# Value products and row sums of attention in 128x32 column tiles

**Profile.** One profiled execution on the slowest core, in us unless ns is written; L12 is line 12 of the kernel. 1 busy time (PEld: TensorE's weight loads), 2 busy tenths in 40 slices (PEclk: granted clock), 3 DMA queues, 4 the chain that ended last, 5 costly groups with the idle time before them and its releaser, 6 DMA issues.

```text
span 2027.5 us, 32923 instructions; the slowest of 8 cores (1999.0 to 2027.5 us)
## 1 busy us (share of the span) xinstructions
PE 1702.7 (84%) x10298; PEld 702.2 (35%) x10298; DVE 1012.5 (50%) x1334; ACT 1356.3 (67%) x1484; POOL 220.9 (11%) x186
## 2 busy tenths in 40 slices
PE   4668789658888998999999898999998989977787
PEld 1224333223333333333333333333333333333443
DVE  6245433157999545435435535435544345266542
ACT  2334354759999878787787876778877767752432
POOL 2223351111112000000000000000000000000100
PEclk9789877779999999999999998999998999989888
DMA  9667665787788421122141111123322111030000
GB/s 209 188 175 213 217 200 173 250 268 253 248 266 264 164 76 56 55 66 66 55 149 55 66 56 65 56 66 103 134 77 66 55 65 46 21 94 0 21 11 21
DMA packets 70062, 237.70 MB, mean 117 GB/s; under 512 B 6480, under 2 KB 33232, under 8 KB 59216
## 3 DMA queue, kind: packets, MB, share of 16 engines
q1 hardware_dynamic: 47792, 162.09, 24.7%
q0 software_dynamic: 22112, 73.51, 12.7%
HBM read 208.40 MB, written 35.65 MB: 120 GB/s over the span
## 4 chain that ended last, share of the span: by engine, by line
PE 50%; ACT 14%; DVE 9%; SPq 9%; DMA 7%; issue 6%; DVEq 4%; POOL 1%; ACTq 1%; POOLq 0%
PE PS L861 11%; ACT Et L984 10%; PE PS L779 8%; PE PS L808 8%; PE PS L797 7%; PE PS L895 7%; SPq L275 6%; PE PS L551 2%; PE PS L832 2%; DMA h<-w2T 2%; DMA b2b<-b2r 2%; ACT h L957 1%; DMA wq_b<-wqE 1%; DVE hm L1113 1%; DVE q2s L1109 1%
## 5 line engine op out<-in xcount | busy, mean ns | idle before, releaser
L984 ACT ACTIVATE Et<-PS,negG 128x1024 bf16<-128x1024 f32 x1024 | 1067.8, 1136 | 285.2 <-PE PS L782 195.3
L779 PE MATMUL PS<-Qp,Kp 64*128 64x512 bf16 x1024 | 393.3, 387 | 92.9 <-ACT Et L984 63.2
L782 PE MATMUL PS<-Qp,Kp 64*128 64x512 bf16 x1024 | 398.9, 393 | 0.0
L797 PE MATMUL PS<-Et,Vp 64*128 64x512 bf16 x1024 | 318.4, 392 | 61.8 <-DVEq L1014 49.7
L800 PE MATMUL PS<-Et,Vp 64*128 64x512 bf16 x1024 | 321.3, 397 | 0.0
L811 PE MATMUL PS<-Et,Vp 64*128 64x512 bf16 x1024 | 314.8, 394 | 0.0
L808 PE MATMUL PS<-Et,Vp 64*128 64x512 bf16 x1024 | 310.3, 388 | 0.3
L861 PE MATMUL PS<-w1q,q1f 128*128 128x512 fp8e4 x1024 | 255.8, 388 | 21.3 <-DVE q1f L1159 21.3
L1165 DVE SCALAR_TENSOR_TENSOR h<-PS,c1o,b1b 128x512 f32<-128x512 f32 x128 | 96.0, 750 | 322.9 <-PE PS L861 321.7
L895 PE MATMUL PS<-w2q,q2f 128*128 128x512 fp8e4 x1024 | 242.5, 384 | 1.6 <-ACT q2f L999 1.6
L779 PEld LDWEIGHTS PS<-Qp,Kp 64*128 64x128 bf16 x1024 | 95.9, 94 | 380.2 <-issue 346.2
(11 more groups left out here) (132 smaller groups left out, 1871.0 us busy)
## 6 DMA issues: line engine op xcount, KB each, us to landing
Vp<-vscr SPq DMA_DIRECT2D x32, 1536.0 KB, 8.4
Kp<-kscr SPq DMA_DIRECT2D x32, 1024.0 KB, 5.9
h<-w2T POOLq DMA_DIRECT2D x64, 512.0 KB, 5.6
xs<-x_tm SPq DMA_DIRECT2D x32, 512.0 KB, 11.4
w1a<-w1T SPq DMA_DIRECT2D x16, 1024.0 KB, 14.9
h<-w1T POOLq DMA_DIRECT2D x32, 512.0 KB, 5.6
vscr<-vst SPq DMA_DIRECT2D x64, 192.0 KB, 3.5
kscr<-kcs SPq DMA_DIRECT2D x64, 128.0 KB
```

The costliest lines, as they stand in the source:

```text
L779: e.matmul(Sp[it % 2][:, 0:512], K[0:64, j * 128:(j + 1) * 128], Q[0:64, :], start=True, stop=True, tile_position=(0, 0), skip_group_check ...
L782: e.matmul(Sp[it % 2][:, 512:1024], K[64:128, j * 128:(j + 1) * 128], Q[64:128, :], start=True, stop=True, tile_position=(64, 0), skip_gro ...
L797: e.matmul(cA, vA(b % 2, j, slice(0, 64)), E[0:64, 0:512], start=(j == 0), stop=False, tile_position=(0, 0), skip_group_check=True)
L984: e.activation(Et[it % NE][:], Sp[it % 2], AF.Exp, bias=negG[:, m:m + 1], scale=SCALE).then_inc(SM["aEX"], 1)
```

**Old kernel.**

- time, median of 3 runs: 2017.32 us (2016.34 to 2023.71)
- the profiled execution: 2029.04 us
- its span on the slowest core (core 4): 2027.5 us
- TensorE matmul busy (PE): 1702.7 us, 84%
- ScalarE busy (ACT): 1356.3 us, 67%
- VectorE busy (DVE): 1012.5 us, 50%
- chain that ended last, largest shares: PE 50%, ACT 14%, DVE 9%, SyncE's queue 9%
- share of PE busy, 800 to 1800 us, per 100 us: 89% to 95%
- share of ACT busy, 500 to 700 us: 95%, 90%

**Reference program.**

```python
q = (x @ Wq.T).reshape(B, S, H, hd)            # k, v likewise; q and k are rotated
scores = jnp.einsum('bhqd,bhkd->bhqk', q, k) / math.sqrt(hd)
attn = jax.nn.softmax(scores, axis=-1)
ctx = jnp.einsum('bhqk,bhkd->bhqd', attn, v)
x = x + ctx.reshape(B, S, D) @ Wo.T            # attention of layernorm(x)
x = x + bitlinear(gelu(bitlinear(layernorm(x), w1, b1)), w2, b2)
```

**Patch.** The products use all 128 keys of a tile as rows and 32 output columns at a time. Four matmuls at column positions 0, 32, 64 and 96 give the values of both heads of one key tile (`values`); four more with a 128x32 tile of ones give the row sums of two key tiles (`sums`). V is stored without ones, 128 columns instead of 192, and ScalarE copies it out of PSUM in one operation instead of two. In qb 1 to 3 both scores of a step are issued first, then values, sums, and the side matmuls. `ctx_copy` makes two copies of 128 partitions instead of four of 64; afterwards it adds the partial sums of the two key-tile parities by four copies of 32 partitions and an addition.

```diff
-    vscr = nc.dram_tensor("vscr", [NP, 128, NKT, VW], BF16).ap()
+    vscr = nc.dram_tensor("vscr", [NP, 128, NKT, 128], BF16).ap()
...
-                dst = vst[tb % 2][:, 4 * hf:4 * hf + 4, i, :]
-                src = bank(2 + v % 2).rearrange("p (m d) -> p m d", d=128)
-                e.activation(dst[:, :, 0:64], src[:, :, 0:64], AF.Copy)
-                e.activation(dst[:, :, 128:192], src[:, :, 64:128], AF.Copy
-                             ).then_inc(SM["aVE"], 1)
+                e.activation(vst[tb % 2][:, 4 * hf:4 * hf + 4, i, :],
+                             bank(2 + v % 2).rearrange(
+                                 "p (m d) -> p m d", d=128),
+                             AF.Copy).then_inc(SM["aVE"], 1)
...
-            def av_first(it):
+            def values(it):
                 b, j = divmod(it, NKT)
                 E = Et[it % NE]
                 if j == 0:
...
                     if b >= 1:
                         e.wait_ge(SM["vEV"], b)
                 e.wait_ge(SM["aEX"], it + 1)
-                if it >= 1:
-                    e.wait_ge(SM["pAV"], av_done[0])
-                e.matmul(cA, vA(b % 2, j, slice(0, 64)), E[0:64, 0:512],
-                         start=(j == 0), stop=False, tile_position=(0, 0),
-                         skip_group_check=True)
-                e.matmul(cB, vB(b % 2, j, slice(64, 128)), E[64:128, 512:1024],
-                         start=(j == 0), stop=False, tile_position=(64, 0),
-                         skip_group_check=True).then_inc(SM["pAVa"], 1)
-
-            def av_second(it):
...
+                for r in range(4):
+                    e.matmul(cV[32 * r:32 * r + 32, :],
+                             Vp[b % 2][:, j, 32 * r:32 * r + 32],
+                             E[:, 512 * (r // 2):512 * (r // 2) + 512],
+                             start=(j == 0), stop=(j == NKT - 1),
+                             tile_position=(0, 32 * r), skip_group_check=True)
+
+            def sums(it):
+                j = it % NKT
+                for r in range(4):
+                    E = Et[(it + r % 2) % NE]
+                    mm = e.matmul(cD[32 * r:32 * r + 32, :], ones_b[:],
+                                  E[:, 512 * (r // 2):512 * (r // 2) + 512],
+                                  start=(j == 0), stop=(j == NKT - 2),
+                                  tile_position=(0, 32 * r),
+                                  skip_group_check=True)
+                    if r >= 2:
+                        mm.then_inc(SM["pAV"], 1)
...
-                score(2 * p + 1)
...
-                for it in its:
-                    av_first(it)
-                    av_begun[0] = it + 1
-                for _ in range(PLAN.burst[qb][ls]):
-                    next(units)
-                if 2 * p + 2 < NIT:
-                    score(2 * p + 2)
-                for it in its:
-                    av_second(it)
...
-                if qb >= 1:
-                    for _ in range(PLAN.ops[qb][ls]):
-                        next(units)
...
+                if qb == 0:
+                    if p == 0:
+                        score(0)
+                    score(2 * p + 1)
+                    for it in its:
+                        values(it)
+                    score(2 * p + 2)
+                    if ls == STEPS - 1:
+                        score(2 * p + 3)
+                    for it in its[::2]:
+                        sums(it)
...
+                else:
+                    if p > STEPS:
+                        score(2 * p)
+                        score(2 * p + 1)
+                    for it in its:
+                        values(it)
+                    for it in its[::2]:
+                        sums(it)
+                    for _ in range(PLAN.burst[qb][ls] + PLAN.ops[qb][ls]):
                         next(units)
...
                 e.wait_ge(SM["pAV"], NKT * (b + 1))
                 e.drain()
-                e.tensor_copy(Dn[0:64, :], cA[64:128, :])
-                e.tensor_copy(Dn[64:128, :], cB[0:64, :])
-                e.tensor_copy(Cn[0:64, :], cA[0:64, :])
-                e.tensor_copy(Cn[64:128, :], cB[64:128, :])
+                e.tensor_copy(Dn[:], cD)
+                e.tensor_copy(Cn[:], cV)
                 e.drain().then_inc(SM["vEV"], 1)
+                for r in range(4):
+                    o = r ^ 1
+                    e.tensor_copy(Tn[32 * r:32 * r + 32, :],
+                                  Dn[32 * o:32 * o + 32, :])
+                e.drain()
+                e.tensor_tensor(Dn[:], Dn[:], Tn[:], ALU.add)
+                e.drain()
```

More of the change, by code:

```diff
@@ L32 @@
 NY = 5
-VW = 192
 STEPS = NP * NKT // 2
@@ L141, in build_nc @@
             "dKS5",
[1 row of a table removed]
-            "dK0", "dK1", "dV0", "dV1", "pSC", "aEX", "pAVa", "pAV", "vEV", "vCTX",
[1 row of a table added]
+            "dK0", "dK1", "dV0", "dV1", "pSC", "aEX", "pAV", "vEV", "vCTX",
             "dB", "dWs0", "dWs1", "dWs2", "dWs3", "vWq", "vW2s", "pW2s",
@@ L154, in build_nc @@
         ones_f = mk(st_all, "ones_f", [128, 128])
+        ones_b = mk(st_all, "ones_b", [128, 32], BF16)
         negG = mk(st_all, "negG", [128, NP])
@@ L198, in build_nc @@
         ksq = [mk(st_A, f"ksq{i}", [128, 512], BF16) for i in range(4)]
-        vst = [mk(st_A, f"vst{i}", [128, NP, 4, VW], BF16) for i in range(2)]
+        vst = [mk(st_A, f"vst{i}", [128, NP, 4, 128], BF16) for i in range(2)]
         w1a = [mk(st_A, f"w1a{i}", [128, 2048]) for i in range(2)]
@@ L320, in _ @@
             e.memset(ones_f[:], 1.0)
+            e.memset(ones_b[:], 1.0)
             e.memset(epsv[:], EPS)
@@ L325, in _ @@
             e.drain().then_inc(SM["vG"], 1)
-            e.memset(vst[0][:], 1.0)
-            e.memset(vst[1][:], 1.0)
-            e.drain().then_inc(SM["vONE"], 1)
             def stats(t):
@@ L456, in evac_v @@
                               16 * NP * (tb // 2))
-                if v == 0:
-                    e.wait_ge(SM["vONE"], 1)
-                dst = vst[tb % 2][:, 4 * hf:4 * hf + 4, i, :]
-                src = bank(2 + v % 2).rearrange("p (m d) -> p m d", d=128)
-                e.activation(dst[:, :, 0:64], src[:, :, 0:64], AF.Copy)
-                e.activation(dst[:, :, 128:192], src[:, :, 64:128], AF.Copy
-                             ).then_inc(SM["aVE"], 1)
+                e.activation(vst[tb % 2][:, 4 * hf:4 * hf + 4, i, :],
+                             bank(2 + v % 2).rearrange(
+                                 "p (m d) -> p m d", d=128),
+                             AF.Copy).then_inc(SM["aVE"], 1)
             def w1abs(ch):
@@ L611, in build_nc @@
         Kp = [mk(st_all, f"Kp{i}", [128, S], BF16) for i in range(2)]
-        Vp = [mk(st_all, f"Vp{i}", [128, NKT, VW], BF16) for i in range(2)]
+        Vp = [mk(st_all, f"Vp{i}", [128, NKT, 128], BF16) for i in range(2)]
         Qp = [mk(st_all, f"Qp{i}", [128, 512], BF16) for i in range(2)]
@@ L625, in build_nc @@
         Cn = mk(st_all, "Cn", [128, 512])
+        Tn = mk(st_all, "Tn", [128, 512])
         wgt = mk(st_all, "wgt", [128, 1024], BF16)
@@ L654, in build_nc @@
         Sp = [PS[:, 0:1024], PS[:, 1024:2048]]
[L655 to L662, removed]
+        cV = bank(4)
+        cD = bank(5)
         SLOT = PLAN.slot
@@ L904, in _ @@
             units = side()
-            av_begun, av_done = [0], [0]
-            score(0)
             for p in range(NIT // 2):
@@ L916, in _ @@
                     its = range(2 * p - 2, 2 * p)
-                for it in its:
-                    av_first(it)
-                    av_begun[0] = it + 1
-                for _ in range(PLAN.burst[qb][ls]):
-                    next(units)
-                if 2 * p + 2 < NIT:
-                    score(2 * p + 2)
-                for it in its:
-                    av_second(it)
-                if len(its):
-                    av_done[0] = its[-1] + 1
-                if qb >= 1:
-                    for _ in range(PLAN.ops[qb][ls]):
-                        next(units)
[L931 to L940, removed]
+                if qb == 0:
[4 more added lines that the diff above has]
+                        values(it)
+                    score(2 * p + 2)
+                    if ls == STEPS - 1:
+                        score(2 * p + 3)
+                    for it in its[::2]:
+                        sums(it)
+                    if ls == 48:
+                        e.wait_ge(SM["vW2s"], 1)
+                        e.matmul(bank(6)[:, 0:1], ones_f[:], w2s1[:],
+                                 start=True, stop=True, skip_group_check=True
+                                 ).then_inc(SM["pW2s"], 1)
+                else:
[7 more added lines that the diff above has]
+                    for _ in range(PLAN.burst[qb][ls] + PLAN.ops[qb][ls]):
+                        next(units)
+            values(NIT - 2)
+            values(NIT - 1)
+            sums(NIT - 2)
             for _ in units:
```

**After the run.** Change in run time: -3.0%.

The changed kernel takes 1957.74 us (median of 4 runs, 1954.32 to 1965.49) against 2016.83 us for the kernel before (median of 4). The ratio is 0.9697, with a 95% interval of 0.9672 to 0.9721: faster by 3.0%, 59 us.

The account below looks back on a forecast made before the run. The prediction took TensorE to set the pace in query blocks 1 to 3 and ScalarE to bound block 0. Its gains, 69 + 10 + 5 - 15, about 69 us, gave 1948 us, range 1905 to 2020 us.

Parts of the forecast that it names:

- one pass of TensorE fewer per step: Query blocks 1 to 3: four product passes become three, so a step falls from 2.70 to about 2.49 us.
- ScalarE's exponential would hold the second score: Blocks 1 to 3: the second score waits for the exponential one step back, so a step takes 2.52 us.
- three gaps: Step of blocks 1 to 3: gaps of about 0.1 us, 0.33 us in all; three changes of shape remain.
- the gain of a step was taken 384 times: Blocks 1 to 3: 0.18 us saved in each of 3 x 128 steps, 69 us.
- the shorter wait for the copies: First products' 28.2 us wait for copies out of PSUM shrinks by about 10 us, two copies replacing four.
- both scores are issued ahead of the wait: Second reason given for the wait for copies out of PSUM shrinking, within the same 10 us.
- The 15 us set against weight loads: Subtracted from the gain for exposed weight loads, since a pass now needs four loads and four matmuls.
- the 5 us given to it: First stage: a few microseconds saved on copies and stores of V, entered as 5 us in the sum.
- Query block 0 stayed as forecast: Query block 0 was said to be bound by ScalarE and to stay as it is.

**Why the prediction was right in direction and range, and where its terms were wrong.**

The prediction was 1948 us, 1905 to 2020 us, faster with a chance of 0.74; measured were 1957.74 us and a ratio of 0.9697 (0.9672 to 0.9721).

**The main cause was named: one pass of TensorE fewer per step.** The forecast said that four 128x32 matmuls with two moving operands share the array as two 64x128 ones did, so that a step with five matmuls of side work has ten passes (matmuls that share the array, starting about 0.22 us after the pass before) instead of eleven, and about 2.49 us instead of 2.70; it took 2.52 us, because ScalarE's exponential would hold the second score. The trace has both: of 167 such steps 93 take 2.49 us, and 63, held by the exponential, take 2.60 us, 2.53 us on average. With the sums issued twice, which adds that one pass with its weight loads, 157 of the 167 were back at 2.70 us, and query blocks 1 to 3 took 1147.5 us, against 1100.2 us in the changed kernel and 1145.6 us before. That shows the cause. It is not the only condition: with the old order of the scores put back alone these blocks took 1132.9 us, with four copies out of PSUM instead of two 1129.2 us. The three losses, 47.3, 32.7 and 29.0 us, add up to far more than the gain of 45.4 us, so none of them is a share of it.

**Three changes of shape remain only because both scores go out together.** The forecast counted three gaps, called them three changes of shape that remain, and did not say what kept them at three. Before, two were changes of shape and the third stood before the second half of the products. With one score issued between values and sums, as in the old order, the column tiles are entered twice per step: the same ten passes took 2.70 us. The Trainium skill, TensorEngine Tiling (Array Packing), section Tiling Modes, says that changing the tiling mode, not just the tile, drains TensorE. By that rule, the trace agrees: 0.31 to 0.33 us between starts at each change, 0.22 within a shape.

**The step that failed: the gain of a step was taken 384 times.** The forecast multiplied 0.18 us by all 384 steps of blocks 1 to 3, 69 us. It was the steps with enough side work for TensorE to set the pace that gained: 206 steps with five or six side matmuls took 542.2 us instead of 564.1, that is 21.9 us in all, 0.11 us each. The mean stays below 0.18 us because a few of them became long: eight of the 167 with five took 2.75 to 4.56 us. Four of these ran in part at a granted clock of 1.2 GHz, and in two ScalarE stood 2.5 to 2.6 us waiting for VectorE between exponentials. Steps without side work stayed at a median of 2.0 us, in which ScalarE runs two exponentials, and the 47 steps with eight or nine short side matmuls took 8.5 us longer, about half of which went away with the old order (126.4 us against 130.7 and 122.2). TensorE's wait of scores for the exponential rose from 19.6 to 46.9 us, mostly in steps without side work and in the third steps told next. On core 0 all steps but those third ones gained 15.4 us.

**The mis-sized term that made up for it: the copies out of PSUM.** The forecast gave 10 us to the shorter wait for the copies. The wait itself fell by 17.7 us, from 28.2 to 10.5 us. The third steps of the head pairs, where the first products wait for the copies, went from 135.0 to 107.4 us on core 0, 27.6 us. With four copies put back they took 125.5 us, 18.1 us more; with the pass put back 116.4 us, 9.0 us more. The two nearly make up the 27.6 us, but the other reason given, that both scores are issued ahead of the wait, was wrong: with the scores apart these steps took 104.0 us, 3.4 us less, so the parts don't add up exactly. What the forecast had no term for is the clock: in these 23 steps it was at 1.2 GHz for 46 us before, for 19 us in the changed kernel and for 39 us with four copies. A third step with five side matmuls and no wait for the copies took 3.9 us before and after, and 3.4 us with the scores apart: there the new order took what the two passes gave. So the net gain lies in the third steps that wait.

**The 15 us set against weight loads did not show.** A column pass with four loads and four matmuls takes 0.22 us, like any other pass. The Trainium skill, TensorEngine Tiling (Array Packing), section Restrictions and Gotchas, says that column tiling excludes Fast Weight Load. Had that made the loads longer than the passes hide, a pass would have taken more than 0.22 us; in the trace it did not.

**The first stage gained more than the 5 us given to it:** 14.5 us by the median of the cores, 11 us without the two cores that ran it at a low clock before. With V stored 192 columns wide again the stage took 6.8 us longer, but cores of one execution differ by up to 24 us, so what made this gain stays open.

**Query block 0 stayed as forecast** (241.8 us before, 238.9 us after), but it was not ScalarE alone that held it. With four copies it took 248.9 us: VectorE comes late to the copies between head pairs there. It took 7.1 us more than before with the same number of copies; that the added sums of parities on VectorE made these, and that the two saved copies pay for them, fits but was not tried alone.

**That the total came within 10 us is luck in part.** The step term was far too large. The copies, the first stage and the 15 us set against weight loads were each off the other way.

**What to carry to other kernels.**

Count the passes of a step and the changes of tile shape together: here two changes cost as much as one pass of 512 columns, and a repacking that saves a pass pays only if the order of issue keeps matmuls of one shape side by side. Multiply a gain per step only by the steps in which the engine that gains sets the pace; sort the steps by their work first. A term for a wait should hold what comes behind it: here the granted clock was at 1.2 GHz behind TensorE's longest wait, and less waiting for the copies went with less time at 1.2 GHz. Reversing one part of a change shows whether the gain needs it, and not its share: here three reversals cost 109 us together, against a gain of 45.4. Where an accumulator is released by copies, count the operations before the release, not the partitions they cover.

**What the runs showed of the hardware that was not expected.**

- Four 128x32 column tiles, two on one moving operand and two on another, run as one pass: 0.22 us per pass of 512 columns in a steady stream.
- A change between 64x128, 128x32 and 128x128 tiles adds about 0.1 us between starts: 0.31 to 0.33 us instead of 0.22.
- After a wait of 6.55 us TensorE's granted clock was 0.50, 1.2 GHz, and passes were 0.43 us apart instead of 0.22.
- VectorE's copy of 512 float32 elements from PSUM takes 0.69 us for 64 partitions and for 128; a copy of 32 partitions between tiles in memory takes 0.42 us.
